# Masked attention: where the turn and the normalisation of the outputs stand in odd groups

## What was changed

In odd groups TensorE's `turn` moves from ahead of the second key tile's scores to behind these scores and behind the later products for the maxima, just ahead of `weigh`. VectorE's `normalise` moves behind the later reductions of that group. Even groups stay as they are.

```diff
@@ VectorE, attend(b)
                     for u in units[1:2]:
                         reduce_unit(b + 1, u)
-                    if g >= 1:
+                    if g % 2 == 0 and g:
                         normalise(b, g - 1)
-                    elif b:
+                    elif g == 0 and b:
                         normalise(b - 1, GROUPS - 1)
                     if n is not None and g == 1:
                         queries_low(n, 0)
...
                     for u in units[2:]:
                         reduce_unit(b + 1, u)
+                    if g % 2:
+                        normalise(b, g - 1)
                     if more and g == 4:
                         split_max(b + 1, 0)
@@ TensorE, attend(b)
-                    if g >= 1:
+                    if g == 0 and b:
+                        turn(b - 1, GROUPS - 1)
+                    elif g % 2 == 0 and g:
                         turn(b, g - 1)
-                    elif b:
-                        turn(b - 1, GROUPS - 1)
                     if to < BATCH:
                         scores(to, h, 1)
...
                     for u in units[1 if g == 5 else 2:]:
                         max_unit(b + 1, u)
+                    if g % 2:
+
+                        turn(b, g - 1)
                     weigh(b, g)
```

## The program it belongs to

```python
x = x + xattn0(layernorm(x), ctx, masks)          # here
x = x + ternary_ffn(layernorm(x))
x = x + gamma * xattn1(layernorm(x), ctx, ctx)
x = x + gated_ffn(layernorm(x))

# xattn0
scores = einsum("bgrqd,bgkd->bgrqk", q, k) / sqrt(16)
scores = where(causal_mask | padding_mask, -inf, scores)
w = softmax(scores, axis=-1)
out = einsum("bgrqk,bgkd->bgrqd", w, v)
return out.reshape(b, 256, 512) @ Wo.T + bo
```

## Where the time went without the edit

| | before |
|---|---|
| time, median of 3 runs | 1623.39 us (1618.18 to 1624.56) |
| time of the profiled execution | 1620.99 us |
| its span | 1619.2 us |
| TensorE busy | 1408.5 us (87%) |
| VectorE busy | 799.6 us (49%) |
| ScalarE busy | 729.1 us (45%) |
| GpSimd busy | 495.2 us (31%) |
| turns of the attention (L1053), first to last start | 94.3 to 507.6 us |

### Profiler output for the unedited kernel

One profiled execution on the slowest core, in us unless ns is written; L12 is line 12 of the kernel. 1 busy time (PEld: TensorE's weight loads), 2 busy tenths in 40 slices (PEclk: granted clock), 3 DMA queues, 4 the chain that ended last, 5 costly groups with the idle time before them and its releaser, 6 DMA issues. The chain is left out here.

```text
span 1619.2 us, 22500 instructions
## 1 busy us (share of the span) xinstructions
PE 1408.5 (87%) x8434; PEld 672.0 (42%) x8434; DVE 799.6 (49%) x1310; ACT 729.1 (45%) x1364; POOL 495.2 (31%) x524
## 2 busy tenths in 40 slices
PE   3678778778785899888699999998999999999998
PEld 3355555545442445444122222224444444444443
DVE  6644664575661777764657666633621321320220
ACT  2166666655663677675155565554420210120220
POOL 7321011164564766774223333015520000000000
PEclk8689999989987999999699999998999999999999
DMA  5645565553642011013524443224412002000000
GB/s 165 138 123 143 125 171 151 137 120 112 145 133 66 32 33 40 21 39 91 149 84 140 130 142 109 71 88 156 122 61 78 1 1 78 0 0 27 25 1 26
DMA packets 89446, 140.68 MB, mean 87 GB/s; under 512 B 8408, under 2 KB 47896, under 8 KB 88800
## 3 DMA queue, kind: packets, MB, share of 16 engines
q1 hardware_dynamic: 76544, 114.16, 25.5%
q10 hardware_dynamic: 12800, 25.17, 5.0%
HBM read 105.85 MB, written 33.46 MB: 86 GB/s over the span
## 5 line engine op out<-in xcount | busy, mean ns | idle before, releaser
L1767 DVE TENSOR_REDUCE c_negmax<-c_psA 128x1 f32<-128x512 f32 x256 | 165.8, 682 | 89.3 <-PE c_psA L1832 87.9
L2100 PE MATMUL d_psGU<-d_zt_hi,d_w_hi 128*128 128x512 bf16 x512 | 195.8, 382 | 3.9 <-ACT d_silu L2033 2.5
L2100 PE MATMUL d_psGU<-d_zt_lo,d_w_hi 128*128 128x512 bf16 x512 | 195.8, 382 | 0.0
L2100 PE MATMUL d_psGU<-d_zt_hi,d_w_lo 128*128 128x512 bf16 x512 | 195.5, 382 | 0.0
L2033 ACT ACTIVATE d_silu<-d_psGU 128x512 f32<-128x512 f32 x64 | 38.2, 596 | 349.0 <-PE d_psGU L2100 348.9
L1725 ACT ACTIVATE c_probs<-c_psB 128x512 f32<-128x512 f32 x256 | 140.2, 595 | 109.2 <-PE c_psB L1845 109.2
L889 DVE TENSOR_REDUCE a_negmax<-a_psX 128x4 f32<-128x1024 f32 x128 | 152.6, 1217 | 37.2 <-PE a_psX L1149 37.2
L747 ACT ACTIVATE a_probs<-a_psB 128x512 f32<-128x512 f32 x256 | 138.1, 592 | 45.0 <-PE a_psB L1161 44.2
L2063 DVE TENSOR_TENSOR d_h<-d_psGU,d_silu 128x512 f32<-128x512 f32 x64 | 44.2, 691 | 223.9 <-PE d_psGU L2100 223.6
L1832 PE MATMUL c_psA<-c_ks,c_qs 96*128 96x512 bf16 x256 | 105.2, 413 | 21.4 <-DVE c_negmax L1767 10.3
L663 POOL TENSOR_SCALAR ternary<-a_tern_stage 128x512 bf16<-128x512 f32 x48 | 93.3, 1959 | 92.9 <-ACT a_tern_stage L735 92.7
(11 more groups left out here) (222 smaller groups left out, 2545.8 us busy)
## 6 DMA issues: line engine op xcount, KB each, us to landing
a_tern_stage<-in_w ACTq DMA_DIRECT2D x32, 768.0 KB, 5.3
d_weight_stage<-in_w_last SPq DMA_DIRECT2D x24, 512.0 KB, 4.1
a_ks<-k_scr SPq DMA_DIRECT2D x8, 768.0 KB
a_qs<-q_scr SPq DMA_DIRECT2D x8, 768.0 KB
c_ks<-k_scr SPq DMA_DIRECT2D x48, 128.0 KB, 2.6
c_qs<-q_scr SPq DMA_DIRECT2D x48, 128.0 KB, 3.0
a_xz<-in_x SPq DMA_DIRECT2D x32, 128.0 KB, 2.9
a_ctx<-in_ctx_t SPq DMA_DIRECT2D x8, 512.0 KB, 4.1
```

What stands on the lines that cost most here:

```text
L1767: v.tensor_reduce(negm[:, u:u + 1], A[:, u % 2, :], AX.X, ALU.max, negate=True)\
L2100: last = pe.matmul(GU[:, 2 * up + i % 2, :], wgu[wh][:, i, up, k, :], zt[zh][:, k, :], start=(k == 0 and j == 0), stop=(k == DC - 1 and j ...
```

## Timing with the edit

The kernel now needs 1.3% less time.

| | before | after |
|---|---|---|
| time, median of 4 runs | 1623.97 us (1618.18 to 1625.26) | 1602.17 us (1597.13 to 1604.70) |
| ratio, 95% interval | | 0.9869 (0.9832 to 0.9905) |
| span of the profiled execution | 1619.2 us | 1595.3 us |
| TensorE busy, whole span | 1408.5 us | 1399.6 us |
| VectorE busy, whole span | 799.6 us | 797.6 us |

The account below looks back on a forecast made before the run. The prediction saw TensorE held up in the masked attention by its turn's wait for VectorE's low half. It took 2.2 us of VectorE's idle in each of seven batches, 15 us, giving 1608 us (1594 to 1621 us).

Parts of the forecast that it names:

- The direction and the time: Whole kernel: faster, at 1608 us (1594 to 1621 us), with chance 0.70 of a gain over 0.5%.
- The turn's wait as what holds TensorE up: Masked attention: TensorE's turn idles 53.7 us for VectorE's low half of the output product; not all of it comes back.
- The size of the gain, taken from VectorE: Groups with maxima: of VectorE's 4.2 us idle ahead of reductions per batch, 2 to 2.8 us return; 15 us over seven batches.
- the idle of 1.47 us: VectorE's idle ahead of its reductions in group 5 of one batch, expected back nearly whole.
- that of 1.84 us: VectorE's idle ahead of its reductions in one batch, expected back in part since weighting and next maxima come sooner.
- The scores as work that fits into the wait: Odd groups: the second key tile's scores, some 0.6 us, run in the turn's wait, with maxima whose bank is already emptied.
- The clock, named as a help and left without a price: TensorE: shorter idle also helps the clock; eight maxima took 1.92 us behind the long wait, 1.04 us elsewhere.
- The way to the other side: Even groups: the later normalisation holds up the next turn by 0.5 us in 32 groups; without gain, about 1639 us.

## Looking back

### Why the prediction was right, and where its sum was not

**The direction and the time.** Forecast were 1608 us (1594 to 1621) and a gain of 15 us; measured were 1602.17 us and 21 us (15 to 27). The main cause of the outcome is TensorE's order. The turn of an odd group waits for the low half of the output product, and the second key tile's scores and later maxima, which do not need it, stood behind it; now they run in that wait. With the turn moved alone the kernel took 1602.17 us (0.9884 of before), with the normalisation moved alone 1621.33 us (1.0001).

**The turn's wait as what holds TensorE up.** Right. Between 90 and 520 us it fell from 56.5 to 16.2 us, and, as forecast, not all of it came back as time: the waits ahead of the scores and the maxima grew by 10.6 and 9.2 us. From the second turn of the attention to the last, TensorE's idle fell by 17.1 us.

**The size of the gain, taken from VectorE.** This step of the sum does not hold. The prediction said that VectorE was near its limit in the groups with maxima, and that half to two thirds of its idle ahead of the reductions, about 2.2 us in each of seven batches, would return; it took these 15 us as the gain. That idle did fall by nearly so much, 12.6 us (35.1 to 22.5 us). But it is no measure of the time. With the turn moved and the normalisation left ahead of the reductions it fell by 18.5 us, to 16.6 us, while VectorE's idle ahead of its reciprocals grew from 18.5 to 47.1 us, and the kernel was as fast as with the whole change. With the scores alone moved it fell by 7.1 us (to 28.0), and the kernel gained 11 us; with useless products in the old order's wait it fell by 12.1 us (to 23.0), though no useful work was moved. So this idle shrinks whenever TensorE gets on sooner; that VectorE sets the pace, no run shows. That 15 us came near to 21 us is in part luck. In the fifth batch, the idle of 1.47 us fell to 0.39 us as forecast, while that of 1.84 us, of which a part was to come back, grew to 2.22 us.

**The scores as work that fits into the wait.** Right, and it carries more than the sum, which gave it no term of its own: with only the scores moved ahead of the turn, the kernel took 1608.58 us (0.9931), 11 us less or about half of the gain. The granted clock of the whole program, as a mean over the runs, was 0.943 there and 0.942 before, so this share is order.

**The clock, named as a help and left without a price.** It is a term of the sum put at nothing, and it is not small. With the order of before and TensorE kept busy in the wait by products of no use, the kernel took 1607.35 us (0.9910, 14 us less than the 1621.49 us of the kernel before in runs beside it), at a granted clock of 0.98 in place of 0.92 in the attention. The change takes a part of that: scores, weighting and maxima took 229.9 us of TensorE's time before, 212.7 us with that filler, 220.6 us after, and 226.6 us with the turn moved alone. Two stretches of the fourth batch show one such fall, before (weighting of group 5, scores and maxima of group 6) and after. The columns are start, us, work, [idle before]:

```profile
285.31 0.41 PE L1053 MATMUL a_psTB<-ident,a_out_sums 128*128 128x128 f32 x2 [1.16 <-DVE a_out_lo L853]
...
287.36 1.93 PE L1172 MATMUL a_psOS<-a_probs,a_v 128*32 128x256 f32 x16
289.23 0.93 PE L1161 MATMUL a_psB<-a_qs,a_ks 115*128 115x256 bf16 x4
...
292.45 1.07 PE L1172 MATMUL a_psOS<-a_probs,a_v 128*32 128x256 f32 x16
```

```profile
278.27 0.38 PE L1055 MATMUL a_psTB<-ident,a_out_sums 128*128 128x128 f32 x2
278.59 1.07 PE L1174 MATMUL a_psOS<-a_probs,a_v 128*32 128x256 f32 x16
279.59 0.61 PE L1163 MATMUL a_psB<-a_qs,a_ks 115*128 115x256 bf16 x4
...
282.63 1.07 PE L1174 MATMUL a_psOS<-a_probs,a_v 128*32 128x256 f32 x16
```

From one weighting to the next it is 5.09 us before (292.45 less 287.36) and 4.04 us after. Of the 1.05 us, the weighting's 1.93 against 1.07 us is the most; no instruction of group 6 was moved. From 287.3 to 289.3 us the clock was granted at 0.50 before, which is 1.2 GHz; from 278.3 to 280.0 us it was at 1.00 after.

**How the 21 us divide.** That the turn's order brings the gain is shown; how much of it comes by way of the clock is shown only roughly, in two ways. With filler in the waits of both orders (granted clock 0.98 and 0.97), the new one was 1597.38 us and the old one 1607.35 us: order is worth about 10 us (5 to 15) there, which leaves some 11 us of the 21 us to the clock. The runs' own clocks put it lower. Over the whole program the granted clock was 0.942 in the mean of the runs before, 0.949 with the change, 0.948 with the turn alone and 0.962 with filler in the old order. Among the 18 runs before, 0.001 more of clock went with some 0.76 us less time (a straight line through them), which makes, as an estimate, 15 us for the filler, where 14 us were measured, and 5 us for the change. The traces with the turn moved differ as well: from the second turn to the last, TensorE's busy time was 317.97 us before, 317.41 us with the turn alone and 312.75 us with the whole change, whose profiled execution was the fastest of its four. So by these two estimates some 5 to 11 us of the 21 us come from fewer falls of the clock and the rest from idle that went; a closer division stays open.

**The way to the other side.** It was that the later normalisation holds up the next even group's turn, for 1639 us. The turn's wait for the normalised outputs is 0.7 us in all after the change and the wait of the step that turns the outputs back is 2.7 us (0.6 us before); the normalisation moved alone cost nothing (1.0001).

### What to carry to other kernels

Where an engine's program has a wait, look at what stands behind it in program order and needs nothing of what is waited for: moving it ahead can pay, even on an engine that is busy most of the time. It need not pay its full length: here the scores, 0.6 us in each of 31 odd groups or some 19 us, paid 11 us when moved alone. The gain is sized at the engine that waits; another engine's idle goes along with it and is no measure of it unless a run shows that this engine sets the pace. And where TensorE waits often, price the clock: filler in the wait, in an unused part of a bank, helps to tell what the clock takes from what the order takes.

### What the runs showed of the hardware

Short waits can be followed by a fall of the clock. In the rows before of the fourth batch a wait of 1.16 us is followed by a weighting of 1.93 us at 1.2 GHz. It is no rule of single waits, since in the first batch a longer one was followed by a weighting of 1.07 us:

```profile
134.33 0.41 PE L1053 MATMUL a_psTB<-ident,a_out_sums 128*128 128x128 f32 x2 [2.54 <-DVE a_out_lo L853]
...
135.11 1.07 PE L1172 MATMUL a_psOS<-a_probs,a_v 128*32 128x256 f32 x16
```

In the old order, 362 matmuls of no use (43.8 us of TensorE's time, nearly all in waits) made the program 14 us faster, while the granted clock of the attention rose from 0.92 to 0.98 of 2.4 GHz. I had not expected that filler pays by itself.

The Trainium skill, on the page TensorE: Matmul & The Clock Gate, section Terms, puts the penalty of a lowered clock at the time spent in it times the share of the pulses left out. By that rule a granted clock of 0.92 over 408.07 us is 0.08 times that, 33 us, and 0.98 over 395.16 us is 8 us, an estimate of 25 us for what the filler gives. The trace agrees only as a bound: 14 us (10 to 19) were measured. The estimate counts the lowered clock over idle time too, and TensorE was idle for 90.10 of the 408.07 us; its scores, weightings and maxima took 17.2 us less with the filler (229.9 to 212.7 us).
